# Moving the transfers of the attention maxima's rows from ScalarE's queue to SyncE's

### What does this kernel compute?

```python
# x + _L1_ffn_ref(layernorm(x)); nh = 4 heads, ne = 4 experts, d = 32, s = 512
sx = jnp.einsum('bsh,ndh->bnsd', x, hl_w) + hl_b[None, :, None, :]
q = jnp.einsum('bnsd,neod->bneso', sx, wq)
k = jnp.einsum('bnsd,nod->bnso', sx, wk)
v = jnp.einsum('bnsd,nod->bnso', sx, wv)
scores = jnp.einsum('bnesd,bntd->bnest', q, k) * d ** 0.5 + causal
att = jax.nn.softmax(scores, axis=-1)
qkv = jnp.einsum('bnest,bntd->bnesd', att, v)
...
gs = jax.nn.softmax(jnp.einsum('bnsf,nef->bnse', out, gate_w) + gate_b[None, :, None, :], axis=-1)
mixed = jnp.einsum('bnsed,bnse->bnsd', out.reshape(b, nh, s, ne, d), gs)
...  # layernorm, two small matrices, layernorm, a softmax gate over the heads
```

### What was edited?

The two DMAs of each "neg" job are no longer issued by ScalarE after its copy. SyncE issues them, from a new function `maxima`, after waiting for the same copy, and it does so in one fixed order with its other transfers: in each turn the rows of tile 2, the stacking of the next sequence, the rows of tile 3, the next sequence's rows of tiles 0 and 1, and the store of the sequence before. Sources, destinations, sizes and semaphores are the same.

```diff
@@ -1782,12 +1782,31 @@
                 sp.wait_ge(x4_ready, b + 1)
                 sp.dma_start(out_v[b], x_all[:, bass.ds(b * T, T), :]).then_inc(stored, 16)
 
+            def maxima(b, par, s):
+                sp.wait_ge(neg_copied, b * len(NEG_SETS) + s + 1)
+                first, count = NEG_SETS[s][0], len(NEG_SETS[s])
+                at = slice(first * P, (first + count) * P)
+                for part in range(2):
+                    row = SPAN + part
+                    sp.dma_start(q1[row:row + 1, par, :, :, at],
+                                 neg_row[part * NH * NX:(part + 1) * NH * NX, at]).then_inc(neg_in[s], 16)
+
             stack(0, 0)
+            maxima(0, 0, 0)
+            maxima(0, 0, 1)
             stack(1, 1)
+            maxima(0, 0, 2)
+            maxima(1, 1, 0)
             with sp.Fori(0, (B - 2) // 2) as pair:
                 for s in range(2):
-                    stack(pair * 2 + s + 2, s)
-                    store(pair * 2 + s)
+                    b = pair * 2 + s + 1
+                    maxima(b, 1 - s, 1)
+                    stack(b + 1, s)
+                    maxima(b, 1 - s, 2)
+                    maxima(b + 1, s, 0)
+                    store(b - 1)
+            maxima(B - 1, (B - 1) % 2, 1)
+            maxima(B - 1, (B - 1) % 2, 2)
             store(B - 2)
             store(B - 1)
             sp.wait_ge(stored, B * 16)
@@ -1881,11 +1900,6 @@
                     if later(b):
                         act.wait_ge(neg_in[s], b * NEG_DMAS * 16)
                     copied(bank, nth, neg_row[:, at], ps[0:2 * NH * NX, 0:count * P], neg_copied)
-                    act.wait_ge(neg_copied, b * len(NEG_SETS) + s + 1)
-                    for part in range(2):
-                        row = SPAN + part
-                        act.dma_start(q1[row:row + 1, par, :, :, at],
-                                      neg_row[part * NH * NX:(part + 1) * NH * NX, at]).then_inc(neg_in[s], 16)
```

### What did one profiled run look like?

The page is one execution under the profiler, slowest core; times in us unless marked ns, Lnnn a source line. Parts: engine busy times, 40 slices in busy tenths (PEclk is TensorE's granted clock), DMA queues, the critical chain, the costliest instruction groups (busy, mean ns, idle before and its releaser), DMA issues.

```text
span 2407.0 us, 45245 instructions
## 1 busy us (share of the span) xinstructions
PE 2074.4 (86%) x13811; PEld 1332.1 (55%) x13875; DVE 1616.5 (67%) x3963; ACT 1192.0 (50%) x2764; POOL 550.6 (23%) x542
## 2 busy tenths in 40 slices
PE   7999999999944599455799999999999999999983
PEld 5888888888943377233344444444444444444441
DVE  4888888888875001576557767678776777767753
ACT  4666666666521243244245555455554454555541
POOL 0000000000037400673002322222232223223223
PEclk9999999999955799667799999999999999999986
DMA  3222222222121421110111110111110111101100
GB/s 120 93 79 92 79 92 79 92 81 90 36 94 49 113 88 62 44 31 9 34 34 35 39 39 17 29 36 36 40 31 15 39 35 40 39 16 31 39 1 9
DMA packets 86157, 123.73 MB, mean 51 GB/s; under 512 B 22996, under 2 KB 47704, under 8 KB 85976
## 3 DMA queue, kind: packets, MB, share of 16 engines
q1 hardware_dynamic: 77656, 107.32, 15.5%
q0 software_dynamic: 5248, 13.64, 1.8%
q10 hardware_dynamic: 3072, 0.53, 0.1%
HBM read 70.32 MB, written 19.14 MB: 37 GB/s over the span
## 4 chain that ended last, share of the span: by engine, by line
PE 35%; issue 7%; DVE 5%; POOL 3%; ACT 1%; ACTq 1%; POOLq 0%; DVEq 0%
PE banks L1958 6%; PE banks L1962 5%; PE banks L1941 4%; PE banks L1998 4%; PE banks L1983 3%; DVE a_top L2116 3%; PE banks L2021 2%; PE banks L2026 2%; PE banks L1944 1%; PE banks L2015 1%; ACTq L1887 1%; PE banks L2000 1%; POOL r L1821 1%; ACT a_prob L1853 1%; PE banks L2040 1%
## 5 line engine op out<-in xcount | busy, mean ns | idle before, releaser
L1853 ACT ACTIVATE a_prob<-banks,exp_scale 128x512 f32<-128x512 f32 x640 | 429.3, 686 | 460.6 <-PE banks L1941 305.3
L2116 DVE TENSOR_REDUCE a_top<-banks 128x1 f32<-128x384 f32 (+3 forms) x704 | 416.4, 636 | 175.0 <-PE banks L2000 170.3
L459 PEld LDWEIGHTS banks<-value,weight 128*128 128x128 f32 x4096 | 470.5, 192 | 32.1 <-issue 30.8
L459 PE MATMUL banks<-value,weight 128*128 (+1 forms) x4096 | 478.2, 276 | 1.4 <-ACT value L335 1.3
L557 DVE SCALAR_TENSOR_TENSOR weight<-q_row,k_steep,adjT 128x512 f32<-128x512 f32 x512 | 350.1, 746 | 14.4 <-issue 9.2
L1941 PE MATMUL banks<-q,k 98*128 98x512 f16 x640 | 249.6, 392 | 30.6 <-ACT a_prob L1853 15.9
L1998 PE MATMUL banks<-k,q 96*128 96x512 f16 (+3 forms) x1024 | 257.9, 309 | 14.3 <-DMA k<-k_lo 4.8
L344 ACT ACTIVATE head_share<-banks,rden 128x128 f32<-128x128 f32 x512 | 146.0, 368 | 177.4 <-DVE rden L568 177.4
L1958 PE MATMUL banks<-a_prob,a_v 128*32 128x512 f32 x1280 | 185.7, 654 | 24.4 <-ACT a_prob L1853 22.5
L1821 POOL TENSOR_TENSOR r<-s,neg_half 128x16 f32<-128x16 f32 x32 | 92.9, 2905 | 375.2 <-DVE s L2068 375.2
L1962 PE MATMUL banks<-a_prob,ones 128*32 128x512 f32 x1280 | 176.7, 626 | 0.0
(11 more groups left out here) (305 smaller groups left out, 3397.0 us busy)
## 6 DMA issues: line engine op xcount, KB each, us to landing
q_row<-q_spread SPq DMA_DIRECT2D x128, 256.0 KB, 3.8
room<-in_adj_dram SPq DMA_DIRECT2D x16, 1024.0 KB, 5.5
q<-q_hi SPq DMA_DIRECT2D x128, 128.0 KB, 2.3
q<-q_lo SPq DMA_DIRECT2D x64, 128.0 KB, 2.3
expert_in<-zero SPq DMA_DIRECT2D x8, 640.0 KB, 6.3
rows<-expert_in SPq DMA_DIRECT2D x8, 640.0 KB, 4.0
expert_out<-y POOLq DMA_DIRECT2D x8, 640.0 KB, 3.2
x_all<-in_x_dram SPq DMA_DIRECT2D x16, 256.0 KB, 2.9
```

Source lines behind the costliest of these rows:

```text
L459: m = nc.tensor.matmul(bank_o[h % 2][:, it // 2, it % 2, :], weight[:, h % 2, jt, it * P:(it + 1) * P], value[:, b % 2, jt, h, :], start=( ...
L1853: nc.scalar.activation(prob[:, prob_slot(par, g), n, :], score_bank(g, n), ACT.Exp, scale=exp_scale[:, 0:1]).then_inc(prob_ready, 1)
L2116: nc.vector.tensor_reduce(top[:, sc, n, experts[0]:experts[-1] + 1], ps[:, 0:width].rearrange("p (e k) -> p e k", e=len(experts)), AX, ALU ...
```

### How fast was the old version?

| | before |
|---|---|
| median of 3 runs | 2407.1 us (2401.48 to 2411.6) |
| profiled execution's own time | 2408.73 us |
| its span | 2407.0 us |
| PE busy over the span | 2074.4 us (86%) |
| ACT busy over the span | 1192.0 us (50%) |
| PE busy in 1500 to 2000 us | 468.27 us of 500 |
| ACT busy in 1500 to 2000 us | 253.23 us of 500 |
| DVE busy in 1500 to 2000 us | 362.99 us of 500 |
| granted TensorE clock in 1500 to 2000 us | 0.96 |

### What was expected?

TensorE sets the pace (busy 468 of 500 us) but waits for late exponentials, 2.4 us a turn; 1.9 us gained over 15 turns, about 28 us, takes 2407 to 2379 us, range 2366 to 2397.

### Did it help?

The edit saved 1.4% of the run time.

The changed kernel takes 2373.8 us (median of 4 runs, 2370.39 to 2378.73) against 2407.24 us for the kernel before beside it: 0.9864 of the time, with a 95% interval from 0.9833 to 0.9895, or 33 us less. Its profiled execution has a span of 2377.0 us (before 2407.0). The forecast was 2379 us.

The account below looks back on a forecast made before the run.

Parts of the forecast that it names:

- The exponential starts at once: ScalarE after tile 3's copy: exponential could begin at about 1600.6, not 1601.87, so TensorE's 1.3 us wait goes almost wholly.
- The second wait has the same cause: TensorE's other late-exponential wait, 14.4 us in 15 waits within 1000 us, put down to rows of tiles 0 and 1.
- Tile 2's issue costs nothing: ScalarE's DMA issue after tile 2's copy costs TensorE nothing in the kernel before the change.
- SyncE gives back up to half a microsecond a turn: Tile 3's second DMA lands near 1603.05, scores start near 1603.15; SyncE's delay may give back up to half a microsecond.
- the term of 1.9 us a turn: Of TensorE's 2.4 us a turn of waits for late exponentials, 1.9 us counted as gained.
- The sum: Whole kernel: 1.9 us a turn over 15 turns is about 28 us, and 2407 less 28 is 2379 us.

### Why was the prediction right?

**The main cause.** ScalarE spent about 1.15 us on issuing each pair of DMAs, between a copy and the exponential that TensorE was to read next. Behind two of the three copies of a turn TensorE ran into that delay: its value matmuls, which read the exponentials, waited 22.5 us, and its score matmuls, which need the PSUM bank that an exponential has read out, 15.9 us over the run. With SyncE issuing, the same waits are 2.0 and 1.0 us, 35.4 us less, and the kernel went from 2407.2 to 2373.8 us. Adding the same issuing back to ScalarE, as transfers into a tile that nobody reads and with SyncE still doing the real ones, brought the waits back (26.7 and 17.0 us) and the time to 2420.3 us. So it is ScalarE's time, not SyncE's queue, that the change is paid for.

**The exponential starts at once, right.** The forecast had the wait of the value matmuls behind tile 3's copy vanish almost wholly. It did: in the changed kernel's trace the exponential starts as the copy ends, and the wait, 1.32 us at the place that the forecast read, is none. Moving only that job's DMAs cut this wait from 22.5 to 2.0 us and the time by 19 us.

**The second wait has the same cause, right.** The forecast put the scores' wait down to the rows of tiles 0 and 1 without having shown it. Moving only these DMAs took that wait from 15.9 to 0.7 us and left the other as it was.

**Tile 2's issue costs nothing, right as far as it can be measured.** Moving only its DMAs left 2401.7 us against 2405.0 us, 0.9985 with an interval from 0.9967 to 1.0004 that holds 1. In that kernel's trace the value matmuls' wait is as before (22.8 us) and the scores' wait 2.9 us shorter (13.0 us), so the issue may cost a few microseconds, but not the third of the gain, 11 us, that its length alone would give.

**SyncE gives back up to half a microsecond a turn, too cautious.** The forecast took the rows to land just before the matmuls that read them, and set half a microsecond aside for SyncE's delay. SyncE gave back nothing: it issues 0.03 us after the copy, the rows land 1.8 us after issue (1.9 before), and no matmul of the changed kernel's steady turns waits for these DMAs. The margin is thin, though: at one copy of tile 3's rows the second DMA, issued near 1588.1 us, is due near 1589.9 by that median, and the scores begin at 1589.98. So the term of 1.9 us a turn, cut from 2.4 for this reason, was a little small; a turn at a granted clock of 0.98 in both kernels became shorter by 2.09 us, 70.71 to 68.62.

On this the Trainium skill, "DMA: Bandwidth & Descriptors", section "Issuing engines are not separate DMA queues", says that starting DMAs on several engines saves only the time on the sequencer that starts them, which it calls usually small beside the DMA. The traces agree on the first half, the landing being 1.9 us from ScalarE and 1.8 us from SyncE; on the second the measurement decides: an issue took 0.55 to 0.6 us against the 1.8 to 1.9 us to its landing, and ScalarE's two, 1.15 us, were on the path.

**The sum, right within 6 us, with a term left out.** The forecast was 28 us of gain and 2379 us; measured were 33 us and 2373.8 us. From the first to the last copy of the rows TensorE's idle time fell by 33.8 us, from 69.9 to 36.1, while its 7011 matmuls were busy 2.5 us longer, 1079.4 instead of 1076.9, as the granted clock went from 0.95 to 0.94. The clock was not in the forecast, and that it cost so little here was luck. It can be larger than the terms that were counted, as the kernel in which only the rows of tiles 0 and 1 moved shows: it kept 22.7 us of waits and was nearly as fast as the whole change, 2376.6 against 2373.8 us, as in its trace (of a run of 2371.0 us) the same matmuls were busy only 1052.8 us, at a clock of 0.97. So the parts do not add up: alone, tile 3's rows gain 19 us, but on top of those of tiles 0 and 1 they and tile 2's together gain only 3.

**What stays open.** Why the clock is granted more when only the rows of tiles 0 and 1 move was not found. No run held the order of the work fixed and changed the clock. Nor was it found why the kernel with the issuing added back is 15 us above the 2405.0 us of the kernel before and not level with it: in its trace the stretch from the first to the last copy of the rows is only some 3 us longer (1150.1 against 1146.8 us).

### What carries over to other kernels?

A DMA issue is work on the engine that issues it, here 0.55 to 0.6 us each, and it counts like an instruction of that length in the engine's fixed order. Look in the trace for the consumer's wait behind each issue: where there was one, moving the issue to an engine that stood idle returned nearly the whole wait; where there was none, it returned nothing that could be told from none. Before moving it, compare issue plus landing with the moment the data is read, and see that the new engine's fixed order never holds a later issue behind an earlier wait. When parts of a change are measured one by one, compare TensorE's busy time over the same matmuls too: here the granted clock moved it by 24 us, more than either wait.

### What did the runs show of the hardware that was not expected?

TensorE's clock falls to its lower level (1.2 GHz) again and again in stretches where TensorE has hardly any idle time. Read in pieces of one microsecond, it falls 23 times (to 0.6 or less) from 1300 to 2270 us of the changed kernel, in 19 of them with TensorE idle for 0.11 us at most in the 4 us before. One of the 23 (stretch, length, busy time of PE, PEld, DVE, ACT, POOL, granted clock, DMA share, GB/s):

```profile
1596.00:1598.00 2.00, 1.96 (x17) 1.44 (x16) 1.97 (x6) 1.10 (x2) 0.00 (x0) 1.00 0.00 0
1598.00:1600.00 2.00, 2.00 (x16) 2.00 (x16) 1.02 (x4) 0.72 (x2) 0.00 (x0) 0.80 0.04 8
1600.00:1602.00 2.00, 2.00 (x9) 0.71 (x13) 1.21 (x4) 0.69 (x1) 0.00 (x0) 0.50 0.00 0
1602.00:1604.00 2.00, 2.00 (x16) 0.55 (x9) 0.00 (x0) 0.00 (x0) 0.00 (x0) 0.50 0.00 0
```

TensorE is busy 1.96 and 2.00 of 2.00 us ahead of the fall, at 1598 us with matmuls on `att` and `a_den` (L2035, L2040), and busy throughout it; 0.50 is 1.2 GHz, 1.00 is 2.4 GHz. From the first to the last copy of the rows the kernel with only the rows of tiles 0 and 1 moved had 16.7 us less idle time than the kernel before and ran at 0.97, the changed kernel had 33.8 us less and ran at 0.94, and the kernel before ran at 0.95: idle time removed is not what orders them.

When both engines issued after the same copy, the cost was not alike: ScalarE's issue, here into a tile that nobody reads, took 702 ns in the median (513 to 997), against 603 ns in the kernel before, where it issued alone, while SyncE's stayed at 551 ns.
